# Four transpose banks, four scale banks, larger weight loads, and attention arithmetic on GpSimd

**Trace summary.** The page is one execution under the profiler, slowest core; times in us unless marked ns, Lnnn a source line. Parts: engine busy times, 40 slices in busy tenths (PEclk is TensorE's granted clock), DMA queues, the critical chain, the costliest instruction groups (busy, mean ns, idle before and its releaser), DMA issues.

```text
span 9241.6 us, 74322 instructions; the slowest of 8 cores (9085.1 to 9241.6 us)
## 1 busy us (share of the span) xinstructions
PE 5868.6 (64%) x25299; PEld 2532.3 (27%) x25740; DVE 1787.4 (19%) x3462; ACT 1271.5 (14%) x2520; POOL 61.8 (1%) x108
## 2 busy tenths in 40 slices
PE   2402344566687657775677578666777477757876
PEld 0101111122333223332333233323333233323332
DVE  3212010022211231122212221222112211222112
ACT  0211000011111121111111111111111211111111
POOL 0000000000000000000000000000000000000000
PEclk9755666777788768887787778777887687777777
DMA  1299999955266506652465436552665065544564
GB/s 44 73 262 180 157 151 157 186 153 182 73 214 205 182 20 216 204 179 92 146 218 171 157 120 222 168 182 62 211 207 181 32 202 193 165 131 137 182 179 158
DMA packets 365014, 1468.38 MB, mean 159 GB/s; under 512 B 28056, under 2 KB 28057, under 8 KB 352217
## 3 DMA queue, kind: packets, MB, share of 16 engines
q1 hardware_dynamic: 316874, 1211.72, 43.0%
q0 software_dynamic: 38560, 218.31, 12.0%
q10 hardware_dynamic: 9216, 33.56, 1.2%
HBM read 1480.33 MB, written 151.13 MB: 177 GB/s over the span
## 4 chain that ended last, share of the span: by engine, by line
PE 56%; DVE 16%; DMA 12%; issue 7%; ACT 5%; another core or an unknown queue 2%; DVEq 1%; SPq 0%; ACTq 0%; POOL 0%; POOLq 0%
PE PS L585 44%; PE PS L711 5%; PE PS L665 5%; DMA wbuf<-qkv_bf 4%; DMA oscbf<-wffnT 3%; DVE actT L669 3%; DMA wbuf<-ffn_bf 2%; DVE res L825 2%; DVE tr L823 2%; DVE ln_bf L651 2%; DVE actT L784 1%; DVE tr L722 1%; ACT qkvsb L847 1%; DMA res<-x_in 1%
## 5 line engine op out<-in xcount | busy, mean ns | idle before, releaser
L585 PE MATMUL PS<-wbuf,actT 128*128 128x512 bf16 x18040 | 4389.9, 404 | 765.5 <-DMA wbuf<-qkv_bf 268.6
L585 PEld LDWEIGHTS PS<-wbuf,actT 128*128 128x128 bf16 x18432 | 1878.7, 102 | 3271.6 <-issue 1562.7
L665 PE MATMUL PS<-ident_sb,ln_bf 128*128 128x128 bf16 x2048 | 473.8, 266 | 1774.5 <-DVE ln_bf L651 1364.9
L665 PEld LDWEIGHTS PS<-ident_sb,ln_bf 128*128 128x128 bf16 x2048 | 208.9, 104 | 2053.2 <-issue 1996.1
L823 DVE TENSOR_TENSOR tr<-PS,oscbf 128x512 f32<-128x512 f32 x256 | 177.1, 692 | 2099.7 <-PE PS L585 2075.7
L602 ACT ACTIVATE ln_bf<-res 128x2048 bf16<-128x2048 f32 x96 | 183.3, 1910 | 2874.2 <-DVE res L825 1326.9
L711 PE MATMUL PS<-ttoep,actT 128*128 128x512 bf16 (+3 forms) x2256 | 488.3, 378 | 104.7 <-DVE res L725 95.1
L674 ACT COPY actT<-PS 128x128 bf16<-128x128 bf16 x1280 | 340.5, 266 | 959.2 <-PE PS L665 959.2
L669 DVE COPY actT<-PS 128x128 bf16<-128x128 bf16 x1280 | 287.9, 225 | 729.0 <-PE PS L665 722.4
L855 DVE TENSOR_TENSOR tr<-qkvsb 128x1024 f32<-128x1024 bf16 x8 | 9.8, 1225 | 1851.1 <-ACT qkvsb L847 1851.1
L847 ACT CAST qkvsb<-PS 128x512 bf16<-128x512 f32 x192 | 112.6, 587 | 1734.5 <-PE PS L585 1719.7
(11 more groups left out here) (159 smaller groups left out, 1416.2 us busy)
## 6 DMA issues: line engine op xcount, KB each, us to landing
wbuf<-ffn_bf SPq DMA_DIRECT2D x512, 1024.0 KB, 7.4
wbuf<-qkv_bf SPq DMA_DIRECT2D x384, 1024.0 KB, 5.6
wbuf<-proj_bf SPq DMA_DIRECT2D x256, 1024.0 KB, 6.9
qkv_bf<-wqkvT POOLq DMA_DIRECT2D x3, 16384.0 KB, 411.0
res<-x_in POOLq DMA_DIRECT2D x16, 2048.0 KB, 12.5
qkvsb<-wffnT POOLq DMA_DIRECT2D x32, 1024.0 KB, 9.7
oscbf<-wffnT POOLq DMA_DIRECT2D x32, 1024.0 KB, 9.7
ffn_bf<-oscbf ACTq DMA_DIRECT2D x64, 512.0 KB, 6.7
```

Of the source, the lines that this page charges most:

```text
L585: e.matmul(psv(bb, g), blocks_actT[bb][:, c * 128:(c + 1) * 128], wbuf[bi][:, cc * COLW + g * 512:cc * COLW + (g + 1) * 512], start=(c == ...
L665: pe_n = pe(lambda e, v=view, sap=src_fn(c): e.transpose(v, sap, ident_sb[:]), inc=True)
```

**Old kernel.**

| What | Value |
|---|---|
| time, median of 2 runs | 9278.59 us (9139.06 to 9418.12) |
| the profiled execution: time, span of its slowest core | 9243.17 us, 9241.6 us |
| busy: PE, DVE, ACT, POOL | 64%, 19%, 14%, 1% of the span |
| the chain that ended last: PE, DVE, DMA, issue, ACT | 56%, 16%, 12%, 7%, 5% |
| in it: transposes L665, their VectorE copies L669 | 5%, 3% |
| transposes L665, from `ln_bf` and from `qkvsb` | 2048 and 512 |
| scalings of `actT`, L784 | 256 |
| waits of the first L585 matmuls for `wbuf<-qkv_bf` | 268.6 us of idle time |
| mean granted TensorE clock, slowest core | 0.763 |

**Task.**

```python
def _L0_attn_a_ref(u, ...):                  # S4: K from a 64-state kernel, then
    y = irfft(rfft(u, n=2*L) * rfft(K, n=2*L), n=2*L)[..., :L]   # causal convolution along the 4096 features
    return y + D[0] * u

def _L0_ffn_ref(x, weight, bias, gate_w, in_channel_scale, out_channel_scale):
    xf = x.reshape(-1, H)
    routing = softmax(xf @ gate_w.T, axis=1)                      # 8 experts
    in_scale = routing @ in_channel_scale
    out_scale = routing @ out_channel_scale
    return (xf * in_scale @ sign(weight).T * out_scale + bias).reshape(B, S, -1)

def _L0_attn_b_ref(tokens, weight_qkv, weight_proj):              # 32 query heads, 8 kv heads, head size 128
    qkv = einsum('sbh,ph->sbp', tokens, weight_qkv)
    ...                                                           # causal softmax over the axis s, of length 2
    return einsum('sbe,he->sbh', out, weight_proj)

x = x + _L0_attn_a_ref(_layernorm(x), ...)
x = x + _L0_ffn_ref(_layernorm(x), ...)
x = x + _L0_attn_b_ref(_layernorm(x), ...)
x = x + _L0_ffn_ref(_layernorm(x), ...)
```

**Patch.** The transposes turn through four PSUM banks in place of two, and the scalings of `actT` through four in place of two (two of these four are the banks that the output scales use next). A weight load brings four chunks (2 MB) in place of two, into three buffers in place of four; a few start-up buffers now share space with others to make room. In the attention the two differences, the four products with q and the eight operations that mix the values go from VectorE to GpSimd; the sums over the head, and the weights' reciprocal, stay on VectorE, and one product buffer is still used for all. Each GpSimd operation waits for the one before it.

```diff
-CPS = 2
+CPS = 4
-NWBUF = 4
+NWBUF = 3
...
         def transposes(i, src_fn, reads_lnbf=True, half_gates=None):
             evs = {}
             for c in range(CH):
-                view = ps_bf(0, c % 2)
+                view = ps_bf(0, c % 4)
...
-                if c >= 2:
-                    which, val = evs[c - 2]
+                if c >= 4:
+                    which, val = evs[c - 4]
                     P.wait("tensor", s_dve if which == 0 else s_act, val)
...
-            ins_mults = [0, 0]
-            gate_bank(1, 2)
-            gate_bank(0, 2)
+            INSLOT = [(0, 2), (1, 2), (0, 3), (1, 3)]
+            ins_mults = [0, 0, 0, 0]
+            for sl in INSLOT:
+                gate_bank(*sl)
             for grp in range(8):
-                pb = grp % 2
-                if ins_mults[pb]:
-                    P.wait("tensor", s_dve, ins_mults[pb])
+                pb, gsl = INSLOT[grp % 4]
+                if ins_mults[grp % 4]:
+                    P.wait("tensor", s_dve, ins_mults[grp % 4])
...
-            P.wait("vector", s_act, qkv_ev)
-            dve(lambda e: e.tensor_sub(dkbuf[:], kview(1), kview(0)))
-            dv_ok = dve(lambda e: e.tensor_sub(dvbuf[:], vview(1), vview(0)), inc=True)
+            s_at = s_atn
+            P.wait("gpsimd", s_act, qkv_ev)
+            def poolop(fn):
+                P.wait("gpsimd", s_at, s_at.n)
+                s_at.n += 1
+                P.emit("gpsimd", lambda e, fn=fn: fn(e).then_inc(s_at.h, 1))
+                return s_at.n
+            poolop(lambda e: e.tensor_sub(dkbuf[:], kview(1), kview(0)))
+            dv_ok = poolop(lambda e: e.tensor_sub(dvbuf[:], vview(1), vview(0)))
+            pr_ok = [0] * 4
             for g in range(4):
-                dve(lambda e, g=g: e.tensor_mul(prodb[:, 0:1024], qview(1, g), dkbuf[:]))
+                pr_ok[g] = poolop(lambda e, g=g: e.tensor_mul(
+                    prodb[:, g * 1024:(g + 1) * 1024] if False else prodb[:, 0:1024],
+                    qview(1, g), dkbuf[:]))
+                P.wait("vector", s_at, pr_ok[g])
                 dve(lambda e, g=g: e.tensor_reduce(
...
+                if g < 3:
+                    P.wait("gpsimd", s_dve, s_dve.n)
...
+            P.wait("gpsimd", s_dve, sig_ok)
             for g in range(4):
                 avw = bass.AP(alph.ap().tensor, 32 + g, [[64, 128], [4, 8], [0, 128]])
-                dve(lambda e, g=g, avw=avw: e.tensor_mul(prodb[:, 0:1024], dvbuf[:], avw))
-                dve(lambda e, g=g: e.tensor_add(qview(1, g), prodb[:, 0:1024], vview(0)), inc=True)
-            at_ok = s_dve.n
+                poolop(lambda e, g=g, avw=avw: e.tensor_mul(prodb[:, 0:1024], dvbuf[:], avw))
+                poolop(lambda e, g=g: e.tensor_add(qview(1, g), prodb[:, 0:1024], vview(0)))
+            at_ok = s_at.n
+            P.wait("tensor", s_at, at_ok)
```

More of the change, by code:

```diff
@@ L140, in build_program @@
         tr2 = sb("tr2", [PB, D // 2], F32)
-        prodb = sb("prodb", [PB, D // 4], F32)
+        prodb = sb("prodb", [PB, 1024], F32)
         gate_sb = sb("gate_sb", [PB, CH * NEXP], BF16)
@@ L155, in build_program @@
         kg_a2 = sb("kg_a2", [64, 1], F32)
+        kg_dre = tr2[0:64, 1024:2048]
+        kg_dim = prodb[0:64, 0:1024]
+        kg_t = qkv_sb[1][:].bitcast(F32)[0:64, 2048:3072]
+        kk_small = tr2[0:4, 0:1024]
         kgv = sb("kgv", [64, 24], F32)
         HL = L // 4
-        kg_dre = sb("kg_dre", [64, HL], F32)
-        kg_dim = sb("kg_dim", [64, HL], F32)
-        kg_t = sb("kg_t", [64, HL], F32)
         kg64 = sb("kg64", [64, 64 * 26], F32)
-        kk_small = sb("kk_small", [4, 1024], F32)
         kmat_bf = sb("kmat_bf", [64, 64], BF16)
@@ L193, in build_program @@
         s_kp = mksem("s_kp")
+        s_atn = mksem("s_atn")
         def pe(fn, inc=False):
@@ L541, in build_program @@
         stream_gate = set()
-        WQUEUE = ["sync", "sync", "sync", "sync"]
+        WQUEUE = ["sync", "sync", "sync"]
         def stream_sub(src_dram, row0, col0, ncols, gate_key):
@@ L678, in transposes @@
                 lnbf_pe[0] = s_pe.n
[L679 to L682, removed]
+            for g in range(4):
+                wg, vg = evs[CH - 4 + g]
+                set_bank(0, g, "dve" if wg == 0 else "act", vg)
             return s_dve.n, s_act.n
@@ L769, in stage1_ffn @@
             P.wait("tensor", s_act, rT_ok)
-            ins_mults = [0, 0]
-            gate_bank(1, 2)
-            gate_bank(0, 2)
+            INSLOT = [(0, 2), (1, 2), (0, 3), (1, 3)]
+            ins_mults = [0, 0, 0, 0]
+            for sl in INSLOT:
+                gate_bank(*sl)
             for grp in range(8):
-                pb = grp % 2
-                if ins_mults[pb]:
-                    P.wait("tensor", s_dve, ins_mults[pb])
+                pb, gsl = INSLOT[grp % 4]
+                if ins_mults[grp % 4]:
+                    P.wait("tensor", s_dve, ins_mults[grp % 4])
                 for cc in range(4):
                     c = grp * 4 + cc
-                    g_pe = pe(lambda e, c=c, cc=cc, i=i, pb=pb: e.matmul(
-                        psv(pb, 2, off=cc * 128, w=128),
+                    g_pe = pe(lambda e, c=c, cc=cc, i=i, pb=pb, gsl=gsl: e.matmul(
+                        psv(pb, gsl, off=cc * 128, w=128),
                         ics_sb[:, c * 128:(c + 1) * 128], routT[i][:],
@@ L783, in stage1_ffn @@
                 P.wait("vector", s_pe, g_pe)
-                ins_mults[pb] = dve(lambda e, grp=grp, i=i, pb=pb: e.tensor_mul(
+                ins_mults[grp % 4] = dve(lambda e, grp=grp, i=i, pb=pb, gsl=gsl: e.tensor_mul(
                     actT[i][:, grp * 512:(grp + 1) * 512],
                     actT[i][:, grp * 512:(grp + 1) * 512],
-                    psv(pb, 2)), inc=True)
-                set_bank(pb, 2, "dve", ins_mults[pb])
+                    psv(pb, gsl)), inc=True)
+                set_bank(pb, gsl, "dve", ins_mults[grp % 4])
             zT_d = s_dve.n
@@ L868, in sub_attn @@
             dve(lambda e: e.tensor_scalar(alph[:, 32:64], alph[:, 32:64], 1.0, None, ALU.add))
-            dve(lambda e: e.reciprocal(alph[:, 32:64], alph[:, 32:64]))
+            sig_ok = dve(lambda e: e.reciprocal(alph[:, 32:64], alph[:, 32:64]), inc=True)
             out0_ok = 0
@@ L872, in sub_attn @@
                 out0_ok = act(lambda e, g=g: e.copy(qview(0, g), vview(0)), inc=(g == 3))
+            P.wait("gpsimd", s_dve, sig_ok)
             for g in range(4):
                 avw = bass.AP(alph.ap().tensor, 32 + g, [[64, 128], [4, 8], [0, 128]])
-                dve(lambda e, g=g, avw=avw: e.tensor_mul(prodb[:, 0:1024], dvbuf[:], avw))
-                dve(lambda e, g=g: e.tensor_add(qview(1, g), prodb[:, 0:1024], vview(0)), inc=True)
-            at_ok = s_dve.n
+                poolop(lambda e, g=g, avw=avw: e.tensor_mul(prodb[:, 0:1024], dvbuf[:], avw))
+                poolop(lambda e, g=g: e.tensor_add(qview(1, g), prodb[:, 0:1024], vview(0)))
+            at_ok = s_at.n
+            P.wait("tensor", s_at, at_ok)
             P.wait("tensor", s_act, out0_ok)
             for i in (0, 1):
-                P.wait("tensor", s_dve, at_ok)
+                P.wait("tensor", s_atn, at_ok)
                 gate_banks_for_pe()
```

**Forecast.** Prediction: serial stages bound the kernel where the change acts, TensorE idling on hand-overs. Profiled 9243 us, minus 450 for transposes, plus 144 for GpSimd, gave about 8937 us; it predicted 8930 us, range 8770 to 9120.

**Outcome.** The edit saved 3.9% of the run time.

The kernel after takes 8804.74 us (median of 11 runs, from 8798.07) where the kernel before, run beside it, takes 9385.49 us (median of 10, from 9132.97). The ratio is 0.9612, 95% interval 0.959 to 0.9635. Of some runs, of before above all, one or both halves of the chip showed a lower granted TensorE clock; the ratio leaves these out, which is why it lies nearer to 1 than the ratio of the medians.

The account below looks back on a forecast made before the run.

Parts of the forecast that it names:

- the main cause: Attention's transposes: with four banks two pairs share one 0.81 us round trip; a set falls from 13 to about 7 us.
- what the first tile swallows: First tile: passes wait for converted weights anyway (268.6 us), swallowing some 30 us of the 480 us transpose saving.
- twice VectorE's 1.23 us: Attention arithmetic: fourteen chained operations a tile at twice VectorE's time on GpSimd cost 18 us with hand-overs, 144 us in all.
- nearly nothing: Scalings: already following each other every 0.79 us with 0.70 us of work, so four banks give them almost no gain.
- The weight loads: nothing, as forecast: Weight passes: larger loads give nothing, and cost perhaps a few us where a pass starts on empty buffers.
- GpSimd at 5 us an operation: Attention arithmetic, strongest contrary case: 53 us more a tile, 420 us in all, time near 9230 us; no separate chance.
- the starting point: Whole kernel: the sum subtracts from the profiled 9243 us of the kernel before.

**Why the prediction was right.**

The prediction was 8930 us with a range of 8770 to 9120 us. The time came to about 8800 us, 3.9% below before; the direction and the main cause held. That the terms also add up to almost the right saving is luck: two errors cancel, as shown below.

**The main cause: four banks share one round trip.** With two PSUM banks each transpose waited until its bank had been copied out. One trip (transpose, hand-over, copy, hand-over) takes 0.81 us, with two banks for two transposes. With four banks alone, put into the kernel before, the time fell to 8661 us, a ratio of 0.9484; with three banks alone it fell to 8810 us. A set of 32 transposes took 13.8 us with two banks, 9.6 us with three and 7.6 us with four, and the trip stayed at 0.81 to 0.82 us. The forecast was 13 us to 7 us, 6 us a set for 80 sets, 450 us after what the first tile swallows. Measured on core 4 of the eight cores the seven later tiles lose 62 us each in transposes, 434 us; of the first tile's ten sets only the four behind the q, k, v passes are counted, about 25 us. That makes 459 us.

**What the first tile swallows** fits, but is not shown sharply. There the q, k, v passes wait for weights that are still being converted and end at 1787 to 1848 us in before and 1804 to 1818 us in after, so the six sets ahead of them seem to gain nothing. The 61 us between the cores of before are more than the 37 us that these sets could have brought.

**GpSimd: right in kind, sized too high.** The forecast took twice VectorE's 1.23 us, 18 us more a tile with the hand-overs, 144 us. The operations took 2.11 to 2.13 us with a bf16 source and 1.91 us with two fp32 ones (one of them broadcast along the head), 1.73 and 1.56 times VectorE, and TensorE waited 12.9 us longer a tile. Over eight tiles its wait is 351.0 us, against 246.7 us with the arithmetic back on VectorE: 104 us. The Trainium skill, "GPSIMD Engine Reference", section 3.1, gives a ratio of 1.96 for an fp32 addition of 2048 columns; at 1024 columns the ratio here is below that in all forms, and the measurement decides.

**The scalings: "nearly nothing" missed a cost.** It is true that they are bound by VectorE, which ends one every 0.79 us with two banks and with four, and four banks brought no gain. But two of the four banks are those of the output scales, which now wait until the last scaling has emptied them. This is read as idle time of 82.8 us ahead of the output scales that was not there before; 40 us of this had before lain among the products that feed the scalings. With the scalings back in two banks the stretch from a block's first scaling product to the next set of transposes was 1.1 us shorter, 14.7 us against 15.8 us. 32 blocks make about 35 us.

**The weight loads: nothing, as forecast,** as far as the runs go, for none has the larger loads alone. With four transpose banks and the old loads of 1 MB, the two passes of a routed sublayer take 126 to 127 us in the mean, and so they do with loads of 2 MB. A tile of the kernel after is 18.4 us longer than one of the kernel with four transpose banks alone; putting the attention back on VectorE takes 12.8 us off it and putting the scalings back in two banks 5.6 us, which leaves nothing for the loads.

**The sum against the total.** The terms as measured, 459 - 104 - 35, and about 10 us for a longer q, k, v pass (below), give 310 us; the forecast's own terms, 450 - 144, gave 306 us. GpSimd, taken 40 us too dear, made up for the 45 us of the scalings and the longer pass, which had no term. Core 4 lost 294 us in all, and the medians of the half of the chip that it belongs to fell from 9106.0 to 8791.9 us, 314 us. In the seven later tiles alone, core 4 lost 304 us, and the terms make 434 - 90 - 31 - 10 = 303 us. The costs also close without before: the kernel with four banks alone took 8661 us, and 104 + 35 us more make 8800 us, where the kernel after is. The forecast's one wrong sum lies outside this: by its own terms GpSimd at 5 us an operation gives 9213 us, not 9230 us.

**The step that failed is the starting point.** The forecast subtracted from 9243 us, the profiled execution of before. The slowest core there had passes at a lower granted clock, and its last two tiles took 2041 us, against 1942 us on core 4; its first tile, waiting for the weights, was 62 us longer. From 9106 us, the median of the other half of the chip, the same sum gives 8800 us. The windows view shows it, first the last q, k, v pass of before on the slowest core, then an ordinary one of before on core 0 (stretch, length, busy us of PE, PEld, DVE, ACT and POOL with counts, granted clock, DMA share, GB/s):

```profile
8604.10:8816.40 212.30, 205.85 (x752) 83.65 (x766) 0.00 (x0) 9.39 (x16) 0.00 (x0) 0.80 0.70 232
```

```profile
2679.60:2858.40 178.80, 173.03 (x768) 75.79 (x768) 0.00 (x0) 9.45 (x17) 0.00 (x0) 0.97 0.82 272
```

The same pass takes 212 us at a mean granted clock of 0.80 and 179 us at 0.97. The cores' view said it beforehand: 9085.1 to 9241.6 us for equal work, with clocks of 0.776 to 0.763.

**What to carry to other kernels.**

A chain of short operations through a ring of buffers runs at the round trip divided by the number of buffers, as the transposes did with two, three and four banks (0.41, 0.27 and 0.20 us each), until an engine in it sets the pace, as VectorE did in the scalings; read the trip from two starts in the timeline, and give the ring enough banks. Before a ring takes banks from the stage that follows, see whether it is bound by its ring at all: here the scalings weren't, and lending them two banks only made the next stage wait. Work in a serial chain gains nothing from an idle engine that is slower. A sum should start from a core whose granted clock was at its usual level, not from the slowest one.

**What the runs showed that was not expected.**

Behind the shorter transposes the q, k, v pass is a little longer. At full clock, behind the first tile, it takes 178.6 us in the mean before, 179.1 us with three transpose banks alone, 179.7 us with four alone and 180.0 us after. The kernels with three and four banks alone have the old weight loads, so it is not these. The first 6 us of such a pass, before, four banks alone, and after, each on core 0 (columns as above):

```profile
4646.10:4652.10 6.00, 6.00 (x22) 2.39 (x23) 0.00 (x0) 0.00 (x0) 0.00 (x0) 0.76 0.01 3
```

```profile
4412.60:4418.60 6.00, 5.99 (x17) 2.27 (x18) 0.00 (x0) 0.00 (x0) 0.00 (x0) 0.58 0.00 0
```

```profile
4451.70:4457.70 6.00, 6.00 (x16) 2.16 (x17) 0.00 (x0) 0.00 (x0) 0.00 (x0) 0.56 0.00 0
```

The transposes themselves run at a granted clock of about 0.5, the level of 1.2 GHz. Behind the longer sets of before the clock rises to 2.4 GHz earlier in the pass: 22 matmuls start in these 6 us, against 16 or 17. Over all cores it is 21 in the mean before, 19 with three banks, 18 with four and 17 after; single passes range from 15 to 23. For the pass that is 1.1 to 1.4 us a tile, 8 to 10 us in the whole. Why the clock rises later behind the shorter sets was not tried.
